# Reordering one GpSimd operation, starting F's products a batch later, and adding each diagonal in one VectorE operation

## The chip, the cores and the metric

The program runs on all 8 cores of one Trainium2 chip; every core runs the same instructions on its own arrangement of the data and nothing passes between cores. The metric is device time in microseconds, of the slowest core. Names of the engines: TensorE (PE, and PEld for its weight loads), VectorE (DVE), ScalarE (ACT), GpSimd (POOL), and SyncE (SP), which issues the DMAs.

## The reference, cut to what matters

A graph layer with batch norms, a residual and a layer norm, then eight Euler steps of a second graph layer, a residual and a layer norm. Shapes: x is 16 x 512 x 128, adj 512 x 512.

```python
deg = sum(A_norm, axis=0) + sum(A_norm, axis=1) - diagonal(A_norm)     # A_norm = adj + I
A_hat = A_norm * rsqrt(deg)[:, None] * rsqrt(deg)[None, :]
agg = einsum('nm,bmd->bnd', A_hat, x)
h = relu(batchnorm(agg @ W1.T + b1)); y = batchnorm(h @ W2.T + b2)     # statistics over all 16 batches
x1 = layernorm(x + y)
# second layer: h = x1 @ fc_in_w.T + fc_in_b, then 8 times h = h + dt * f
f = alph * 0.5 * (adj @ h - h) + h @ w_eff - h + x1                    # w_eff = w * clip(d) @ w.T
out = layernorm(x1 + h)
```

## The kernel before

Every core computes the first layer for all 16 batches (the batch norms need all of them) and the second for its own two. Every fp32 product is made of three fp32r products: each operand is split into a high part (ScalarE rounds it) and a low part (a subtraction on VectorE or GpSimd), and TensorE multiplies high by high, high by low and low by high (`split_mm`, L974).

**First stage, one pass of a loop per batch b = 0 to 15.** TensorE's queue holds, in this order: `aggregate(b)`, 12 products of 512 columns (the four node tiles of A_hat, X_hi or X_lo of batch b as weights), and `hidden(b - 1)`, 6 products of 512 columns (W1). A batch therefore is 18 products. Around each batch the other engines do this chain: VectorE `agg_scale(b)` (L729, PSUM times dinv_row into ag); ScalarE `agg_high(b)` (L470, ag_hi), then two `z_store` (L477), then `x_high(b + 2)` (L449, X_hi of the batch after next, into a ring of two); GpSimd `x_low(b + 2)` (L344, X_lo). `aggregate(b)` waits for X_lo of its batch. VectorE makes ag_lo (L733) and batch norm statistics (L737) in between.

**Side work laid into the batches**, all of it preparation of the second stage:
- R's powers, R^0 to R^8. `r_power(k)` on TensorE doubles them; `r_powers(k)` on VectorE copies them out (R_pow, L676, and R_hi, L677); `r_low(k)` on GpSimd writes R_lo (L332). `r_power(3)` stands on TensorE behind `hidden(1)` in batch 2 and needs `r_low(2)` (a 128x256 operation, R^3 and R^4).
- F's products, `f_mul(0)` to `f_mul(5)`: one per batch from batch F_FROM on, behind `hidden(b - 1)`; each is three products of 384 columns. `f_mul(0)` needs all of R_lo, that is `r_low(3)` (128x512, on GpSimd in batch 3 behind `pt_scale(3)`). `f_store(i)` on ScalarE (L486) takes each out of PSUM; G's sums on GpSimd begin in batch 8 and wait for the first three.
- P and its transpose. `pn_scale` (ScalarE, L492) and `pt_scale` (GpSimd, L348) make four tiles each; then `add_diagonal` on VectorE (L748) adds a scaled identity to the four diagonal 128x128 blocks, in batch 3 for Pn and in batch 4 for A_T; `p_high` and `pt_high` on ScalarE and `pn_low` and `pt_low` on GpSimd split the results. P's square is taken on TensorE behind the last batch.

VectorE's `split_fb` (L719 to L722) stands in batch 0: b_32, b_hi, b_lo and f_lo, each 128x128, and behind it `agg_scale(1)` (L729).

The order on each engine is the order of the code, in queues that run in order; semaphores are the only link between them. There is no scheduler.

**Second stage** (about 93 to 130 us): batch norm, relu and the W2 products. **Third** (to the end): layer norm of the own batches, the powers, the output.

Of the kernel before, what the change touches and what calls it, by code (L numbers as in the profile page):

```python
# [19 lines left out]
ALU = mybir.AluOpType  # L20
ACT = mybir.ActivationFunctionType
# [3 lines left out]
P = 128  # L25
EPS = 1e-5
STEPS = 8
DT = 1.0 / STEPS
LEVELS = STEPS // 2
GE = "sem-ge"  # L30
# [12 lines left out]
def gnn_core(nc, x, adj_t, adj, vectors, weights, out):  # L43
    B = x.shape[0]
    D = P
    T = adj.shape[1]
    N = T * P
# [8 lines left out]
    with ExitStack() as ctx:  # L56
# [3 lines left out]
        def at(name, kb, shape, dt=F32):  # L60
            return nc.alloc_sbuf_tensor_at(name, shape, dt, offset=base + int(kb * 1024))


        zT = at("zT", 0, [P, FH, B, N])

        V_hi = at("V_hi", 0, [P, 2, T, OWN, D], F32R)
# [37 lines left out]
        h_lo = [at(f"h_lo{i}", kb, [P, 3, N], F32R) for i, kb in enumerate((128, 136, 152))]  # L104
        SLOTS = len(h_hi)

        A_T = at("A_T", 144, [P, T, N])
        xy = at("xy", 144, [P, OWN, T, D])
        ag_32 = at("ag_32", 152, [P, 2, N])
        A_n = at("A_n", 156, [P, T, N])  # L110
        Pn_32 = at("Pn_32", 164, [P, T, N])

        P2_32 = at("P2_32", 164, [P, T, N])
        X_ring = at("X_ring", 172, [P, RING, N])
# [16 lines left out]
        ident = at("ident", 199.5, [P, P])  # L131
# [31 lines left out]
        b_hi = at("b_hi", 85.5, [P, P], F32R)  # L163
        b_lo = at("b_lo", 86, [P, P], F32R)
        g_tmp = at("g_tmp", 87.5, [P, 2, STEPS, D])
        assert base + 207.5 * 1024 <= nc.sbuf_usable_end

        def cols(k, n):
# [3 lines left out]
        al, c_n, c_d, c_dn, c_rs, c1 = (cols(32 + T * i, T) for i in range(6))  # L172
# [8 lines left out]
        def sem(name):  # L181
            return ctx.enter_context(nc.semaphore(name))
# [15 lines left out]
            "Ah_hi_ready", "Ah_ready", "dinv_row_mm", "dinv_row_ready"))  # L198
        al_ready, c_ready, c_row_mm, c_row_ready = (sem(n) for n in (
            "al_ready", "c_ready", "c_row_mm", "c_row_ready"))  # L200
        Pn_scaled, PT_scaled = sem("Pn_scaled"), sem("PT_scaled")
        g_scaled, g_added = sem("g_scaled"), sem("g_added")
        Pn_32_ready, Pn_hi_ready, Pn_ready, PT_32_ready, PT_hi_ready, PT_ready = (sem(n) for n in (
            "Pn_32_ready", "Pn_hi_ready", "Pn_ready", "PT_32_ready", "PT_hi_ready", "PT_ready"))
# [74 lines left out]
        SPLIT_PAIRS = range(1, PAIRS - 1)  # L279


        F_FROM, PN_FROM, PT_FROM = 4, 4, 5


        G_SHARES = {7: 6, 8: 6, 9: 6, 10: 6, 11: 6, 12: 3, 13: 3}
# [35 lines left out]
        def _(pool):  # L321
# [8 lines left out]
            def r_low(k):  # L330
                a, z = POWERS[k]
                pool.tensor_tensor(R_lo[:, a:z], R_pow[:, a:z], R_hi[:, a:z].bitcast(F32),  # L332
                                   ALU.subtract).wait_op(R_hi_ready, k + 1, GE).then_inc(R_ready, 1)
# [9 lines left out]
            def x_low(b):  # L343
                pool.tensor_tensor(X_lo[:, b % 2], x_tile(b), X_hi[:, b % 2].bitcast(F32), ALU.subtract).wait_op(  # L344
                    X_hi_ready, b + 1, GE).then_inc(X_split, 1)
# [22 lines left out]

            r_low(1)
            for b in range(B - 2):  # L370
                x_low(b + 2)
                if b == 1:
                    r_low(2)
                    pool.wait_ge(Ah_ready, T)
                    pool.wait_ge(c_row_ready, 1)
                    pt_scale(0)
                elif b == 2:
                    pt_scale(1)
                    pt_scale(2)
                elif b == 3:  # L380
                    pt_scale(3)
                    r_low(3)
                elif b in (PN_FROM, PN_FROM + 1):
                    pn_low(2 * (b - PN_FROM))
                    pn_low(2 * (b - PN_FROM) + 1)
                elif b in (PT_FROM + 1, PT_FROM + 2):
                    pt_low(2 * (b - PT_FROM - 1))
                    pt_low(2 * (b - PT_FROM - 1) + 1)
                for m in G_ADDS.get(b, ()):
                    if m == 0:  # L390
                        pool.wait_ge(F_evac, STEPS + 1)
                    g_add(m)
# [42 lines left out]
            part = y_out[:, T - 2, OWN - 1]  # L435
# [4 lines left out]
        def _(act):  # L440
# [48 lines left out]
            def pn_scale(tiles):  # L489

                for t in tiles:
                    act.activation(Pn_32[:, t], A_n[:, t], ACT.Copy, scale=c_n[:, t:t + 1]).then_inc(Pn_scaled, 1)  # L492

            terms = [(m, k) for m in range(STEPS) for k in range(STEPS - m)]

            def g_scale(count):
# [8 lines left out]
                del terms[:count]  # L505

            def p_high():
                act.wait_ge(Pn_32_ready, T)
                for t in range(T):
                    act.activation(Pn_hi[:, t], Pn_32[:, t], ACT.Copy).then_inc(Pn_hi_ready, 1)  # L510

            def pt_high():
                act.wait_ge(PT_32_ready, T)
                for t in range(T):
                    act.activation(PT_hi[:, t], A_T[:, t], ACT.Copy).then_inc(PT_hi_ready, 1)

# [12 lines left out]
            for b in range(B):  # L529
                if b < B - 1:  # L530
                    agg_high(b)
                if b >= 1:
                    for f in range(FH):
                        z_store(b - 1, f)
                if b + 2 < B:
                    x_high(b + 2)
                if F_FROM <= b < F_FROM + 6:
                    f_store(b - F_FROM)
                if b in (1, 2):
                    if b == 1:  # L540
                        act.wait_ge(c_ready, 1)
                        act.wait_ge(adj_in, 16)
                    pn_scale(range(2 * b - 2, 2 * b))
                if b == PN_FROM:
                    p_high()
                if b == PT_FROM:
                    pt_high()
                if b in G_SHARES:
                    g_scale(G_SHARES[b])
                if b == B - 1:  # L550
                    act.activation(G_hi[:], G_32[:], ACT.Copy).wait_op(g_added, STEPS, GE).then_inc(G_hi_ready, 1)
# [98 lines left out]
        def _(dve):  # L650
# [60 lines left out]
            dve.tensor_tensor(W2_lo[:], w2_raw, W2_hi[:].bitcast(F32), ALU.subtract).wait_op(  # L711
                W_hi_ready, 2, GE).then_inc(W_ready, 1)

            dve.tensor_scalar(c_d, al, -DT * 0.5, 1.0 - DT, ALU.mult, ALU.add)
            dve.tensor_scalar(c_dn, al, -DT, 1.0 - DT, ALU.mult, ALU.add)

            def split_fb():

# [22 lines left out]
                n = linked(dve.tensor_tensor(c_rs, rs, c_n, ALU.mult).wait_op(dve_link, c_link, GE))  # L741
                dve.tensor_tensor(c1, c_rs, c_d, ALU.add).wait_op(dve_link, n, GE).then_inc(c1_ready, 1)

            def add_diagonal(tile, factor, scaled, ready):

                for t in range(T):
                    part = tile[:, t, t * P:(t + 1) * P]
                    dve.scalar_tensor_tensor(out=part, in0=ident[:], scalar=factor[:, t:t + 1], in1=part, op0=ALU.mult,  # L748
                                             op1=ALU.add).wait_op(scaled, t + 1, GE).then_inc(ready, 1)

            def z_stats_psum(b, f):

# [2 lines left out]
            for b in range(B - 1):  # L755
                agg_scale(b)
                if b >= 2:
                    z_stats(b - 2, 1)
                agg_low(b)
                if b >= 1:  # L760
                    z_stats(b - 1, 0)
                if b == 0:
                    r_powers(2)
                    split_fb()
                if b == 2:
                    r_powers(3)
                if b == 3:
                    row_factor()
                if b == PN_FROM - 1:
                    add_diagonal(Pn_32, c_d, Pn_scaled, Pn_32_ready)  # L770
                if b == PT_FROM - 1:
                    add_diagonal(A_T, c_dn, PT_scaled, PT_32_ready)
            z_stats(B - 3, 1)
            agg_scale(B - 1)
            z_stats_psum(B - 2, 0)
# [121 lines left out]
            n = x_moments(1, range(0, 1))  # L897
# [397 lines left out]
```

## Time and profile before

| | before |
|---|---|
| time, median of 3 runs | 186.37 us (185.45 to 186.4) |
| the profiled execution's own time | 186.66 us |
| its span, slowest core (core 5) | 184.9 us |
| spans of the eight cores | 181.5 to 184.9 us |
| TensorE busy, of the span | 166.3 us (90%) |
| VectorE, ScalarE, GpSimd busy | 131.1, 105.5, 85.7 us |
| mean granted TensorE clock, core 5 | 1.000 |

Times in a timeline are from the start of the span. A row's idle time in square brackets is what its engine waited before it, and for whom; it counts from the end of the operation before, and for TensorE that end is modelled, later than the moment at which the next product could start. For TensorE, therefore, differences of starts are read.

### The profile page before, as it was taken

What the parts mean: (1) busy time and instruction counts of PE and PEld (TensorE: products, weight loads), DVE (VectorE), ACT (ScalarE), POOL (GpSimd) and SP (SyncE); (2) the same over time, 40 slices, a digit from 0 to 9 for tenths busy, and PEclk for the clock granted to TensorE, in tenths of its full rate; (3) what the DMA queues carried; (4) which work ended last, traced back from release to release, by engine and by line L of the source; (5) the groups of instructions that cost most, each with busy time, mean ns of one, the idle gap of its engine ahead of it and who ended that gap; (6) DMA issues with size and microseconds to landing.
All of it is one profiled execution on the core that took longest, in us unless ns stands there. A gap on an engine that the chain in (4) does not pass through costs nothing.

```text
span 184.9 us, 2546 instructions; the slowest of 8 cores (181.5 to 184.9 us)
## 1 busy us (share of the span) xinstructions
PE 166.3 (90%) x831; PEld 135.1 (73%) x831; DVE 131.1 (71%) x265; ACT 105.5 (57%) x228; POOL 85.7 (46%) x93
## 2 busy tenths in 40 slices
PE   4598997979999999999999989879798999999990
PEld 3467885857878888888666655457668999999980
DVE  0569268699958768776877999997897922424674
ACT  2577139517798887877389999900666311111323
POOL 3050126982689998878000564829489200000001
PEclk9999999999999999999999999999999999999999
DMA  4995021210122500000000000000000000000003
GB/s 78 305 344 154 0 59 44 75 57 0 57 57 60 159 12 2 2 0 4 0 0 0 0 0 0 2 4 0 0 0 0 4 0 0 4 0 0 0 4 113
DMA packets 3900, 7.38 MB, mean 40 GB/s; under 512 B 432, under 2 KB 1072, under 8 KB 3760
## 3 DMA queue, kind: packets, MB, share of 16 engines
q1 hardware_dynamic: 3888, 7.22, 13.4%
q8 instruction: 7, 0.11, 0.3%
q14 instruction: 5, 0.04, 0.1%
HBM read 6.69 MB, written 0.52 MB: 39 GB/s over the span
## 4 chain that ended last, share of the span: by engine, by line
PE 56%; DVE 21%; ACT 8%; issue 7%; POOL 3%; DMA 3%; SPq 0%; DVEq 0%; ACTq 0%; POOLq 0%
PE banks L974 51%; DVE h_lo L819 4%; ACT zT L560 3%; DMA vec<-vectors 3%; DVE h_hi L816 2%; DVE st L797 2%; DVE x L869 2%; PE banks L1118 2%; POOL X_lo L344 1%; POOL R_lo L332 1%; ACT sum_junk L454 1%; PE banks L1030 1%; ACT X_hi L449 1%; DVE st_y L951 1%; DVE x_lo L876 1%
## 5 line engine op out<-in xcount | busy, mean ns | idle before, releaser
L974 PE MATMUL banks<-Ah_hi,X_hi 128*128 128x512 f32 x64 | 26.3, 410 | 0.0
L974 PE MATMUL banks<-Ah_hi,X_lo 128*128 128x512 f32 x64 | 25.9, 405 | 0.0
L974 PE MATMUL banks<-Ah_lo,X_hi 128*128 128x512 f32 x64 | 25.9, 404 | 0.0
L344 POOL TENSOR_TENSOR X_lo<-X_ring,X_hi 128x512 fp32r<-128x512 f32 x12 | 15.7, 1306 | 17.2 <-ACT X_hi L449 17.2
L470 ACT ACTIVATE ag_hi<-ag 128x512 fp32r<-128x512 f32 x15 | 9.5, 634 | 18.7 <-DVE ag L729 18.7
L560 ACT ACTIVATE zT<-zT,small 128x1024 f32<-128x1024 f32 (+1 forms) x20 | 19.9, 1058 | 0.4 <-DVE small L791 0.4
L729 DVE TENSOR_TENSOR ag<-banks,dinv_row 128x512 f32<-128x512 f32 x16 | 11.0, 686 | 12.4 <-PE banks L974 9.4
L626 ACT ACTIVATE V_hi<-V 128x256 fp32r<-128x256 f32 x16 | 6.4, 419 | 22.6 <-DVE V L920 22.6
L477 ACT ACTIVATE zT<-banks 128x512 f32<-128x512 f32 x32 | 17.4, 591 | 3.3 <-DVE st L753 3.2
L737 DVE BATCH_NORM_STATS2 st<-zT 128x6 f32<-128x512 f32 x28 | 19.0, 681 | 0.0
L733 DVE TENSOR_TENSOR ag_lo<-ag,ag_hi 128x512 fp32r<-128x512 f32 x15 | 15.0, 1000 | 5.3 <-ACT ag_hi L470 4.3
L974 PE MATMUL banks<-V_hi,P_hi 128*128 128x256 f32 x64 | 18.1, 283 | 0.0
L974 PE MATMUL banks<-V_hi,P_lo 128*128 128x256 f32 x64 | 18.1, 283 | 0.0
L974 PE MATMUL banks<-V_lo,P_hi 128*128 128x256 f32 x64 | 18.1, 283 | 0.0
L436 POOL TENSOR_SCALAR y_out<-y_out,mv_y,rs_y 128x128 f32<-128x128 f32 x1 | 0.8, 786 | 36.5 <-DVE rs_y L953 36.5
L400 POOL TENSOR_TENSOR h_lo<-zT,h_hi 128x512 fp32r<-128x512 f32 x6 | 9.7, 1622 | 16.9 <-ACT h_hi L564 15.3
L920 DVE TENSOR_TENSOR V<-banks,ZB 128x256 f32<-128x256 f32 x12 | 4.9, 425 | 13.8 <-PE banks L974 13.8
L974 PEld LDWEIGHTS banks<-Ah_lo,X_hi 128*128 128x128 f32 x64 | 12.6, 197 | 2.9
L974 PEld LDWEIGHTS banks<-Ah_hi,X_hi 128*128 128x128 f32 x64 | 12.6, 197 | 2.8 <-POOL X_lo L344 0.3
L974 PEld LDWEIGHTS banks<-Ah_hi,X_lo 128*128 128x128 f32 x64 | 12.6, 197 | 2.4
L366 POOL TENSOR_TENSOR G<-G,g_tmp 128x384 f32<-128x384 f32 (+3 forms) x15 | 13.2, 895 | 0.3
L974 PE MATMUL banks<-h_hi,W_hi 128*128 128x512 f32 x22 | 12.7, 575 | 0.0
(204 smaller groups left out, 475.8 us busy)
## 6 DMA issues: line engine op xcount, KB each, us to landing
X_ring<-x SPq DMA_DIRECT2D x14, 256.0 KB, 2.9
A_T<-adj_t SPq DMA_DIRECT2D x4, 256.0 KB, 5.2
A_n<-adj SPq DMA_DIRECT2D x1, 1024.0 KB, 10.0
X_own<-x SPq DMA_DIRECT2D x2, 256.0 KB, 3.4
out<-y_out SPq DMA_DIRECT2D x4, 128.0 KB, 1.8
raw<-weights SPq DMA_DIRECT2D x1, 320.0 KB, 6.4
vec<-vectors SPq DMA_DIRECT2D x1, 73.5 KB, 5.1
```

The costliest lines, as they stand in the source:

```text
L344: pool.tensor_tensor(X_lo[:, b % 2], x_tile(b), X_hi[:, b % 2].bitcast(F32), ALU.subtract).wait_op(X_hi_ready, b + 1, GE).then_inc(X_split, 1)
L366: added = pool.tensor_tensor(G_32[:, slots], G_32[:, slots], g_tmp[:, m % 2, slots], ALU.add)
L400: pool.tensor_tensor(h_lo[j % SLOTS][:, 2], zT[:, 1, 2 * j + 1], h_hi[j % SLOTS][:, 2].bitcast(F32), ALU.subtract).wait_op(h_hi1, n + 1, G ...
L470: act.activation(ag_hi[:, b % 2], ag_32[:, b % 2], ACT.Copy).wait_op(ag32_ready, b + 1, GE).then_inc(ag_hi_ready, 1)
L477: act.activation(zT[:, f, b], z_bank(b, f), ACT.Copy).wait_op(z_done, FH * b + f + 1, GE).then_inc(z_stored, 1)
L560: act.activation(z, z, ACT.Relu, bias=t1[:, f:f + 1], scale=s1[:, f:f + 1]).then_inc(h_ready, 1)
L626: act.activation(V_hi[:, i % 2, t], V_32[:, t], ACT.Copy).wait_op(V_sum, T * i + t + 1, GE).then_inc(V_hi_ready, 1)
L729: dve.tensor_tensor(ag_32[:, b % 2], bank[b % 2], dinv_row[:], ALU.mult).wait_op(agg_done, b + 1, GE).then_inc(ag32_ready, 1)
L733: dve.tensor_tensor(ag_lo[:, b % 2], ag_32[:, b % 2], ag_hi[:, b % 2].bitcast(F32), ALU.subtract).wait_op(ag_hi_ready, b + 1, GE).then_inc ...
L737: return dve.bn_stats(st1[:, f, b], zT[:, f, b]).wait_op(z_stored, FH * b + f + 1, GE)
L819: dve.tensor_tensor(lo, z, hi.bitcast(F32), ALU.subtract).wait_op(h_hi0, j + 2, GE).then_inc(h_lo0, 1)
L974: done = pe.matmul(dst, w, m, start=begin, stop=end, skip_group_check=shared)
```

## The change

Three edits. (1) On GpSimd, `r_low(2)` stands ahead of `x_low(3)` in batch 1. (2) F_FROM is 5: the six F products and their six stores on ScalarE move one batch on, to batches 5 to 10. (3) ScalarE writes four scaled identities into a new tile eye_d in batch 2 (for Pn) and four in batch 3 (for A_T), each 128x128; VectorE then adds each diagonal in one `tensor_tensor` over a strided view of the four blocks (128 partitions x 4 blocks x 128, 640 elements apart) instead of four `scalar_tensor_tensor`. That operation waits for all four scaled tiles and for the four identities. Nothing else of ScalarE's, VectorE's, SyncE's or TensorE's order moves, and no DMA is added.

```diff
+            both = at(name, kb, [P, T * (N + P)])
+            return (both[:, 0:T * N].rearrange("p (t n) -> p t n", t=T),
+                    both[:].rearrange("p (t n) -> p t n", t=T)[:, :, 0:P])
...
-        F_FROM, PN_FROM, PT_FROM = 4, 4, 5
+        F_FROM, PN_FROM, PT_FROM = 5, 4, 5
...
             for b in range(B - 2):
+                if b == 1:
+                    r_low(2)
                 x_low(b + 2)
                 if b == 1:
-                    r_low(2)
                     pool.wait_ge(Ah_ready, T)
...
+            def eye_scale(copy, factor):
+
+                if copy == 0:
+                    act.wait_ge(c_d_ready, 2)
+                for t in range(T):
+                    scaled = act.activation(eye_d[:, copy, t], ident[:], ACT.Copy, scale=factor[:, t:t + 1])
+                scaled.then_inc(eye_scaled, 1)
...
             def p_high():
-                act.wait_ge(Pn_32_ready, T)
+                act.wait_ge(Pn_32_ready, 1)
...
+                if b == PN_FROM - 2:
+                    eye_scale(0, c_d)
+                if b == PT_FROM - 2:
+                    eye_scale(1, c_dn)
...
-            def add_diagonal(tile, factor, scaled, ready):
-
-                for t in range(T):
-                    part = tile[:, t, t * P:(t + 1) * P]
-                    dve.scalar_tensor_tensor(out=part, in0=ident[:], scalar=factor[:, t:t + 1], in1=part, op0=ALU.mult,
-                                             op1=ALU.add).wait_op(scaled, t + 1, GE).then_inc(ready, 1)
+            def add_diagonal(copy, blocks, scaled, ready):
+
+                dve.wait_ge(scaled, T)
+                dve.tensor_tensor(blocks, blocks, eye_d[:, copy], ALU.add).wait_op(eye_scaled, copy + 1, GE).then_inc(
+                    ready, 1)
```

The first place is on GpSimd, from batch 0 to batch 2. The row R_lo of 128x256 is `r_low(2)`; rows X_lo are `x_low`, rows A_T with c_row are `pt_scale`. Before:

```order
L344 TENSOR_TENSOR X_lo<-X_ring,X_hi 128x512 x2
L332 TENSOR_TENSOR R_lo<-R_pow,R_hi 128x256
L348 TENSOR_TENSOR A_T<-A_T,c_row 128x512
L344 TENSOR_TENSOR X_lo<-X_ring,X_hi 128x512
L348 TENSOR_TENSOR A_T<-A_T,c_row 128x512 x2
```

And of the change (its line numbers differ by the added lines):

```order
L352 TENSOR_TENSOR X_lo<-X_ring,X_hi 128x512
L340 TENSOR_TENSOR R_lo<-R_pow,R_hi 128x256
L352 TENSOR_TENSOR X_lo<-X_ring,X_hi 128x512
L356 TENSOR_TENSOR A_T<-A_T,c_row 128x512
L352 TENSOR_TENSOR X_lo<-X_ring,X_hi 128x512
```

The 128x256 operation has moved from behind X_lo of batch 3 to between X_lo of batch 2 and X_lo of batch 3.

The second place is on TensorE, at the end of batch 4: the last products of `hidden(3)` (weights W, data ag), `f_mul(0)` (f_hi, f_lo), and the first of `aggregate(5)`. Before:

```order
L974 MATMUL banks<-ag_hi,W_hi 128x512
L974 MATMUL banks<-ag_hi,W_lo 128x512
L974 MATMUL banks<-ag_lo,W_hi 128x512
L974 MATMUL banks<-R_hi,f_hi 128x384
L974 MATMUL banks<-R_lo,f_hi 128x384
L974 MATMUL banks<-R_hi,f_lo 128x384
L974 MATMUL banks<-Ah_hi,X_hi 128x512
```

And of the change, the same place:

```order
L994 MATMUL banks<-ag_hi,W_hi 128x512
L994 MATMUL banks<-ag_hi,W_lo 128x512
L994 MATMUL banks<-ag_lo,W_hi 128x512
L994 MATMUL banks<-Ah_hi,X_hi 128x512
L994 MATMUL banks<-Ah_hi,X_lo 128x512
L994 MATMUL banks<-Ah_lo,X_hi 128x512
```

The three F products have moved 18 products on, to the end of batch 5, and so has each later F product by a batch.

## Rows read from the trace of the kernel before

**Rows 1.** Head of the page, slowest core

```profile
span 184.9 us, 2546 instructions; the slowest of 8 cores (181.5 to 184.9 us)
```

**Rows 2.** Busy time by stretch: start:end, length, then each engine

```profile
42.00:92.50 50.50, 50.46 (x221) 41.24 (x222) 39.07 (x54) 38.62 (x108) 37.17 (x34) 1.00 0.11 32
```

**Rows 3.** TensorE's waits by releaser: total us, times, longest

```profile
PE banks L974 <- POOL R_lo L332: 2.9, 2, 1.7
```

**Rows 4.** Timeline of TensorE: start us, length us, operation, idle before

```profile
29.38 0.39 PE L974 MATMUL banks<-ag_hi,W_lo 128*128 128x512 f32 x1
...
29.60 0.39 PE L974 MATMUL banks<-ag_lo,W_hi 128*128 128x512 f32 x1
...
31.23 0.50 PE L974 MATMUL banks<-R_hi 128*128 128x512 f32 x1 [1.24 <-POOL R_lo L332]
...
32.03 0.40 PE L974 MATMUL banks<-Ah_hi,X_hi 128*128 128x512 f32 x1
...
39.98 0.39 PE L974 MATMUL banks<-ag_lo,W_hi 128*128 128x512 f32 x1
...
42.02 0.41 PE L974 MATMUL banks<-R_hi,f_hi 128*128 128x384 f32 x1 [1.66 <-POOL R_lo L332]
...
42.62 0.39 PE L974 MATMUL banks<-Ah_hi,X_hi 128*128 128x512 f32 x1
...
51.73 0.34 PE L974 MATMUL banks<-R_hi,f_lo 128*128 128x384 f32 x1
...
52.08 0.50 PE L974 MATMUL banks<-Ah_hi,X_hi 128*128 128x512 f32 x1
```

**Rows 5.** The same view of TensorE on core 6

```profile
38.35 0.41 PE L974 MATMUL banks<-R_hi,f_hi 128*128 128x384 f32 x1 [1.66 <-POOL R_lo L332]
```

**Rows 6.** Timeline of GpSimd, same columns

```profile
18.11 0.91 POOL L332 TENSOR_TENSOR R_lo<-R_pow,R_hi 128x128 fp32r<-128x128 f32 x1 [5.40 <-DVE R_hi L677]
...
29.21 1.28 POOL L344 TENSOR_TENSOR X_lo<-X_ring,X_hi 128x512 fp32r<-128x512 f32 x1 [3.85 <-ACT X_hi L449]
...
30.46 0.72 POOL L332 TENSOR_TENSOR R_lo<-R_pow,R_hi 128x256 fp32r<-128x256 f32 x1
...
37.89 1.31 POOL L344 TENSOR_TENSOR X_lo<-X_ring,X_hi 128x512 fp32r<-128x512 f32 x1 [1.25 <-ACT X_hi L449]
...
40.46 1.30 POOL L332 TENSOR_TENSOR R_lo<-R_pow,R_hi 128x512 fp32r<-128x512 f32 x1
...
50.73 1.30 POOL L344 TENSOR_TENSOR X_lo<-X_ring,X_hi 128x512 fp32r<-128x512 f32 x1 [1.67 <-ACT X_hi L449]
```

**Rows 7.** Timeline of VectorE, same columns

```profile
18.61 0.43 DVE L714 TENSOR_SCALAR small<-small 128x4 f32<-128x4 f32 x1
...
24.98 0.41 DVE L677 TENSOR_SCALAR R_hi<-banks 128x256 fp32r<-128x256 f32 x1
...
25.31 0.28 DVE L719 TENSOR_SCALAR b<-ident,vec 128x128 f32<-128x128 f32 x1
...
25.62 0.23 DVE L720 CAST b_hi<-b 128x128 fp32r<-128x128 f32 x1
...
26.29 0.68 DVE L729 TENSOR_TENSOR ag<-banks,dinv_row 128x512 f32<-128x512 f32 x1
...
37.97 4.21 DVE L748 SCALAR_TENSOR_TENSOR Pn<-ident,small,Pn 128x128 f32<-128x128 f32 x4
...
44.69 3.20 DVE L748 SCALAR_TENSOR_TENSOR A_T<-ident,small,A_T 128x128 f32<-128x128 f32 x4
```

**Rows 8.** Timeline of ScalarE, same columns

```profile
27.01 0.63 ACT L470 ACTIVATE ag_hi<-ag 128x512 fp32r<-128x512 f32 x1 [3.02 <-DVE ag L729]
...
28.50 0.63 ACT L449 ACTIVATE X_hi<-X_ring 128x512 fp32r<-128x512 f32 x1
...
58.80 1.34 ACT L502 ACTIVATE g_tmp<-R_pow 128x128 f32<-128x128 f32 x6
```

**Rows 9.** One line's operations on VectorE: duration ns min/median/max

```profile
L733 DVE TENSOR_TENSOR ag_lo<-ag,ag_hi x15: 691/876/1561, 23.5 to 86.8; 128x512 fp32r<-128x512 f32 x15
```

More of the change, by code:

```diff
@@ L61, in at, with tiles_and_blocks @@
             return nc.alloc_sbuf_tensor_at(name, shape, dt, offset=base + int(kb * 1024))
+        def tiles_and_blocks(name, kb):
+            both = at(name, kb, [P, T * (N + P)])
+            return (both[:, 0:T * N].rearrange("p (t n) -> p t n", t=T),
+                    both[:].rearrange("p (t n) -> p t n", t=T)[:, :, 0:P])
         zT = at("zT", 0, [P, FH, B, N])
@@ L105, in gnn_core @@
         SLOTS = len(h_hi)
-        A_T = at("A_T", 144, [P, T, N])
+        A_T, A_T_blocks = tiles_and_blocks("A_T", 144)
         xy = at("xy", 144, [P, OWN, T, D])
@@ L110, in gnn_core @@
         A_n = at("A_n", 156, [P, T, N])
-        Pn_32 = at("Pn_32", 164, [P, T, N])
+        Pn_32, Pn_32_blocks = tiles_and_blocks("Pn_32", 164)
         P2_32 = at("P2_32", 164, [P, T, N])
@@ L165, in gnn_core @@
         g_tmp = at("g_tmp", 87.5, [P, 2, STEPS, D])
+        eye_d = at("eye_d", 87.5, [P, 2, T, P])
         assert base + 207.5 * 1024 <= nc.sbuf_usable_end
@@ L200, in gnn_core @@
             "al_ready", "c_ready", "c_row_mm", "c_row_ready"))
-        Pn_scaled, PT_scaled = sem("Pn_scaled"), sem("PT_scaled")
+        Pn_scaled, PT_scaled, c_d_ready, eye_scaled = (sem(n) for n in (
+            "Pn_scaled", "PT_scaled", "c_d_ready", "eye_scaled"))
         g_scaled, g_added = sem("g_scaled"), sem("g_added")
@@ L512, in pt_high @@
             def pt_high():
-                act.wait_ge(PT_32_ready, T)
+                act.wait_ge(PT_32_ready, 1)
                 for t in range(T):
@@ L712, in _ @@
                 W_hi_ready, 2, GE).then_inc(W_ready, 1)
-            dve.tensor_scalar(c_d, al, -DT * 0.5, 1.0 - DT, ALU.mult, ALU.add)
-            dve.tensor_scalar(c_dn, al, -DT, 1.0 - DT, ALU.mult, ALU.add)
+            dve.tensor_scalar(c_d, al, -DT * 0.5, 1.0 - DT, ALU.mult, ALU.add).then_inc(c_d_ready, 1)
+            dve.tensor_scalar(c_dn, al, -DT, 1.0 - DT, ALU.mult, ALU.add).then_inc(c_d_ready, 1)
             def split_fb():
@@ L769, in _ @@
                 if b == PN_FROM - 1:
-                    add_diagonal(Pn_32, c_d, Pn_scaled, Pn_32_ready)
+                    add_diagonal(0, Pn_32_blocks, Pn_scaled, Pn_32_ready)
                 if b == PT_FROM - 1:
-                    add_diagonal(A_T, c_dn, PT_scaled, PT_32_ready)
+                    add_diagonal(1, A_T_blocks, PT_scaled, PT_32_ready)
             z_stats(B - 3, 1)
```

## The prediction

> **What bounds the kernel now.** I read the head of the page first: a span of 184.9 us on the slowest core [rows 1]; that execution's own time was 186.66 us, so 1.76 us lie around the span. The table of busy time by stretch comes next: from 42 to 92.5 us TensorE is busy 50.46 of 50.50 us [rows 2], so in those batches only TensorE's own work counts, and the other engines' only where one comes late. TensorE's waits by releaser then name what comes late: GpSimd's R_lo, twice, 2.9 us together [rows 3]. The timeline shows where, and there starts are to be read. Products of 512 columns follow each other in 0.227 us (29.38, 29.60; over a batch of 18 that is 4.09 us) [rows 4].
> - Stall A, ahead of `r_power(3)`: the last product of `hidden(1)` starts at 29.60, so the next could start at 29.83; it starts at 31.23 [rows 4].
> - Stall B, ahead of `f_mul(0)`: 39.98, so 40.21 was possible; it is 42.02, and these three take 0.60 us (to 42.62) where 3 x 0.17 (384/512 of 0.227) = 0.51 is usual [rows 4]. Core 6 shows the same wait of 1.66 us [rows 5]; all eight cores do, within 0.1 us.
> - Stall C, ahead of `aggregate(7)`: 51.73 + 0.17 = 51.90 was possible, 52.08 it is [rows 4], because X_lo of batch 7 ended at 50.73 + 1.30 = 52.03 [rows 6].
>
> Why R_lo is late: `r_low(2)` ran at 30.46, directly behind X_lo of batch 3 (29.21 to 30.49) [rows 6], though R_hi, its last input, was written at 24.98 + 0.41 = 25.39 [rows 7], and GpSimd stood idle 3.85 us ahead of 29.21 [rows 6]. `r_low(3)` ran from 40.46 to 41.76 [rows 6].
>
> **The change, part by part.**
>
> *`r_low(2)` first.* It can start at about 25.45 and ends 0.72 later, 26.17 [rows 6]: stall A's releaser is 3.7 us ahead of need. `r_power(3)` then starts at 29.83 and its three products end at 29.83 + 3 x 0.227 = 30.51. What is late next is X_lo of batch 3: undisturbed it ends at 30.49 [rows 6], and TensorE could go on at about 30.53. So 32.03 [rows 4] becomes 30.53: 1.50 us at most.
>
> But the operation now runs beside VectorE's `split_fb` (25.31, 25.62) and just ahead of `agg_scale(1)` at 26.29 [rows 7]. VectorE and GpSimd hold each other up: a 128x4 operation of VectorE that began at 18.61 took 0.43 us and ended at 19.04, when GpSimd's R_lo, in flight from 18.11 for 0.91 us, ended at 19.02; and four additions of 128x128 took 4.21 us beside three GpSimd operations on end [rows 6, 7]. So b_hi, due at 25.62, is to be held until GpSimd's 26.17: 0.55 us. Bounds: 0 if VectorE's four operations keep GpSimd out instead, 0.72 if the whole GpSimd operation falls in. I take 0.5, near the upper end, because b_hi and b_lo each wait for the one before them and leave gaps in which GpSimd gets in.
>
> The Trainium skill, page "SBUF — State Buffer", section "Who interferes with whom", says that issue order decides who blocks: whichever of the two comes first has the shared port for its whole instruction. By it, b_32 at 25.31 is ahead of R_lo at 25.45 and would hold GpSimd back, but b_hi at 25.62 comes after; its sum lies between 0 and 0.55 us, as mine does.
>
> The delay passes on one for one. agg_scale(1) starts at 26.29; ScalarE's ag_hi at 27.01 waited for it, X_hi of batch 3 at 28.50 stands in a back-to-back row behind that, X_lo follows at 29.21 [rows 6 to 8]. So X_lo of batch 3 ends at 30.49 + 0.5 = 30.99, `aggregate(3)` starts at 31.04, and its first product takes 0.11 longer, as the first one behind a wait does (0.50 us at 31.23 and 52.08 against 0.39 [rows 4]). Worth of this edit: 32.03 - 31.04 - 0.11 = **0.88 us**.
>
> *F from batch 5.* All of batches 3 and 4 on TensorE now shift with `aggregate(3)`, about 0.9 us ahead, and `r_low(3)` no longer has to be there at the end of batch 4 but one batch, 4.09 us, later. By the new order batch 5 ends at 31.15 + 3 x 4.09 = 43.4. `r_low(3)` comes behind X_lo of batch 5 and `pt_scale(3)`; that X_lo started at 37.89 [rows 6], now about 37.0, so R_lo is whole at about 40.9, 2.5 us ahead of need. Stall B goes, with nothing in its place: (42.02 - 40.21) + (0.60 - 0.51) = **1.90 us**. The six F products are the same work in other batches; the sixth lies in batch 10. On ScalarE, `f_store` leaves batch 4 and joins `g_scale` in batch 10, 3 activations of 0.2 each, under TensorE's 4.09.
>
> *The diagonals.* Four operations of 4.21 us and four of 3.20 us [rows 7] become one each. The trace of before has no such strided operation. Nearest is ag_lo, two SBUF inputs, 128x512: 0.69 us alone, 1.56 us at most beside GpSimd [rows 9]. The bounds are 0.69 and 4.2 us (held as long as the four were); I take 1.5 us, since one operation meets one GpSimd operation. VectorE thus gains 2.7 and 1.7 us. Whether it reaches TensorE is told by the chain of a batch: from agg_scale(1) at 26.29 to X_lo's end at 30.49 it takes 4.20 us [rows 6, 7], while from the end of `aggregate(b)` to the start of `aggregate(b + 2)` TensorE has 6 + 12 + 6 products, 24 x 0.227 = 5.45 us. So agg_scale may be some 1.1 us late (1.6 us with an F product between) before TensorE waits. With the diagonal from about 37.1 to 38.7, agg_scale(4), possible at 38.1, is 0.6 late: hidden. The second lies about 41.4 to 43.0, and makes agg_scale(5) 0.8 late: hidden too. Stall C, which is of this kind, goes: 0.18 + 0.11 = **0.29 us**.
>
> *The identities.* Eight activations of 128x128. Six like them took 1.34 us [rows 8], so four take 0.9 us. The first four end at about 34.8, with agg_scale(3) done at about the same time; the second four lie behind X_hi of batch 5, where ScalarE waits for VectorE. Cost 0; without that cover 0.9 us each against the 1.1 us of slack.
>
> **Sum.** 0.88 + 1.90 + 0.29 = 3.07 us. Own time 186.66 - 3.07 = 183.6 us, span 181.8 us. The median of the runs is 0.29 us below the profiled execution: 186.37 - 3.07 = **183.3 us**. Behind batch 7 everything waits for TensorE's batches or for what they feed, with no input that comes by a clock of its own, so the whole shift reaches the end. All cores wait alike, so the slowest core has it too.
>
> **Rivals.**
> 1. *VectorE is not held by the early R_lo.* For it: while VectorE had operations of W_lo back to back, GpSimd's 128x128 R_lo took 0.91 us, so GpSimd can be the one that waits [rows 6]. Against it: the held operation at 18.61 [rows 7]. Worth 0.5 us more: 3.57, 182.8 us.
> 2. *The slack is eaten.* A diagonal held through two GpSimd operations (2.7 us) and the identities uncovered (0.9 us): agg_scale(4) 0.6 + 1.2 + 0.9 = 2.7 late against 1.6, stall 1.1 us: gain 2.0, 184.4 us.
> 3. *Each single addition is held as long as the four were, 4.2 us.* agg_scale(4) is then 3.3 late, TensorE waits 3.3 - 1.6 = 1.7 us; the same in the next batch 4.2 + 0.6 against 1.6, some 2.7 us. Together 4.4 against 3.07: slower by 1.3, 187.7 us. It decides from 4.0 us of new stalls, gain and 0.93 us of threshold together. For it: the 4.21 us of before [rows 7]; against it: those were four operations with a GpSimd one between each, and no single one of 512 elements took over 1.56 us [rows 9].
> 4. *It does not do what it says.* TensorE meets another late input at the same places, so that both stalls stay and only C goes: 186.1 us. Against it: X_lo of batch 3 was done at 30.49, and is the only other input due then.
>
> **How the numbers follow.** A measurement of this kernel tells a difference of about 0.5%, 0.93 us, from none. Forecast (gain 2.6 to 3.3 us) 0.60; rival 1 0.17; rival 2 0.13; rival 3 0.04; rival 4 0.04; 0.02 for what I have not thought of. The range reaches from rival 1 less 0.4 of spread (the three runs lie within 0.95 us) to rival 2 with 0.2: 182.4 to 184.6 us. Faster 0.92, same 0.04, slower 0.04.
>
> **What would show it.** R_lo of 128x256 at about 25.5 on GpSimd; b_hi or its neighbour of over 0.5 us; no wait for R_lo on TensorE; a wait of about 0.5 us for X_lo ahead of `aggregate(3)`, `f_mul(0)` at about 43; one addition of 0.7 to 1.6 us in each of batches 3 and 4; TensorE unbroken from there. Wrong would be a wait for X_lo, ag_hi or ag_lo in batches 5 to 9, an addition over 2 us, or a span shortened by less than the stalls that went, which would put the loss into the second or third stage.

## The result: 184.66 us, 1.1% faster, two thirds of the forecast gain

| | before | changed |
|---|---|---|
| median, 7 runs each | 186.18 us (185.45 to 186.78) | 184.66 us (183.57 to 185.14) |
| ratio, 95% interval | | 0.9892 (0.9861 to 0.9923) |
| span of the profiled execution | 184.9 us | 183.1 us |
| first stage, median of the eight cores | 71.76 us | 69.79 us |
| rest, from the first stage's end to the end of the span | 91.96 us | 92.05 us |

The ratio is a gain of 2.0 us (1.4 to 2.6); the medians differ by 1.5 us. The fourth row of the table is the sharper measure, used from here on: **the first stage**, from the start of dinv_row on ScalarE to the first batch norm aggregation on VectorE. The start of dinv_row itself varies from 17.4 to 21.6 us over the cores and kernels, with the arrival of the inputs; what follows repeats within some 0.1 us on most cores. On the changed kernel's slowest core (core 3) it is the difference of these two starts, 90.93 - 21.16 = 69.77 us:

```profile
21.16 0.60 ACT L544 ACTIVATE dinv_row<-banks 128x512 f32<-128x512 f32 x1 [3.40 <-PE banks L1018]
```

```profile
90.93 1.02 DVE L801 BATCH_NORM_AGGREGATE small<-st 128x2 f32<-128x96 f32 x2
```

The stage became 1.97 us shorter where 3.07 was forecast, and the rest of the program did not change. TensorE's waits by releaser, changed kernel; the second row answers to [rows 3], and its 0.3 us lies at 13.0 us, ahead of `r_power(1)`:

```profile
PE banks L994 <- POOL X_lo L352: 0.9, 2, 0.6
...
PE banks L994 <- POOL R_lo L340: 0.3, 1, 0.3
```

Both long waits for R_lo are gone. In TensorE's timeline (start, length, operation) the rows that answer to [rows 4] are `r_power(3)`, `aggregate(3)`, then ag_lo's product in `hidden(4)`, `f_mul(0)`, and `aggregate(6)`:

```profile
29.66 0.39 PE L994 MATMUL banks<-R_hi 128*128 128x512 f32 x1
...
30.76 0.50 PE L994 MATMUL banks<-Ah_hi,X_hi 128*128 128x512 f32 x1 [0.25 <-POOL X_lo L352]
...
41.98 0.39 PE L994 MATMUL banks<-ag_hi,W_lo 128*128 128x512 f32 x1
...
42.34 0.50 PE L994 MATMUL banks<-ag_lo,W_hi 128*128 128x512 f32 x1
...
42.67 0.39 PE L994 MATMUL banks<-ag_hi,W_hi 128*128 128x512 f32 x1
...
43.37 0.33 PE L994 MATMUL banks<-R_hi,f_hi 128*128 128x384 f32 x1
...
43.72 0.34 PE L994 MATMUL banks<-R_hi,f_lo 128*128 128x384 f32 x1
...
44.68 0.50 PE L994 MATMUL banks<-Ah_hi,X_hi 128*128 128x512 f32 x1 [0.62 <-POOL X_lo L352]
...
45.01 0.40 PE L994 MATMUL banks<-Ah_hi,X_lo 128*128 128x512 f32 x1
```

`r_power(3)` starts at 29.66, one product behind `hidden(1)`, with no wait. `aggregate(3)` waits for X_lo and starts 9.60 us after dinv_row; the forecast was 31.04 - 21.41 = 9.63. `f_mul(0)` follows at once. But two waits are new. ag_lo's product starts at 42.34 where 41.98 + 0.23 = 42.21 was possible, and the one behind it 0.33 later and not 0.23: 0.23 us. And `aggregate(6)` starts at 44.68 where 43.72 + 0.17 = 43.89 was possible, again with 0.10 more behind it (45.01): 0.89 us. Together 1.12 us, and 3.07 - 1.12 = 1.95, the measured 1.97.

VectorE's timeline, which answers to [rows 7], shows where they come from: b_hi, agg_scale(1), agg_scale(3), ag_lo(3), row_factor's two operations (L762, a multiplication, and L763, an addition), the Pn addition, agg_scale(4), the A_T addition:

```profile
25.38 0.67 DVE L741 CAST b_hi<-b 128x128 fp32r<-128x128 f32 x1
...
26.49 0.68 DVE L750 TENSOR_TENSOR ag<-banks,dinv_row 128x512 f32<-128x512 f32 x1
...
34.22 0.68 DVE L750 TENSOR_TENSOR ag<-banks,dinv_row 128x512 f32<-128x512 f32 x1
...
35.60 1.41 DVE L754 TENSOR_TENSOR ag_lo<-ag,ag_hi 128x512 fp32r<-128x512 f32 x1
...
37.53 0.92 DVE L762 TENSOR_TENSOR small<-small 128x4 f32<-128x4 f32 x1
...
38.48 1.21 DVE L763 TENSOR_TENSOR small<-small 128x4 f32<-128x4 f32 x1
...
39.61 0.68 DVE L768 TENSOR_TENSOR Pn<-Pn,eye_d 128x512 f32<-128x512 f32 x1
...
40.22 0.68 DVE L750 TENSOR_TENSOR ag<-banks,dinv_row 128x512 f32<-128x512 f32 x1
...
42.81 0.67 DVE L768 TENSOR_TENSOR A_T<-A_T,eye_d 128x512 f32<-128x512 f32 x1
```

And GpSimd's, which answers to [rows 6]: R_lo of 128x256, X_lo of batch 5, pt_scale(3), R_lo of 128x512, X_lo of batch 6:

```profile
25.22 0.74 POOL L340 TENSOR_TENSOR R_lo<-R_pow,R_hi 128x256 fp32r<-128x256 f32 x1
...
37.13 1.29 POOL L352 TENSOR_TENSOR X_lo<-X_ring,X_hi 128x512 fp32r<-128x512 f32 x1 [0.68 <-ACT X_hi L458]
...
38.38 1.29 POOL L356 TENSOR_TENSOR A_T<-A_T,c_row 128x512 f32<-128x512 f32 x1
...
39.63 1.82 POOL L340 TENSOR_TENSOR R_lo<-R_pow,R_hi 128x512 fp32r<-128x512 f32 x1
...
43.13 1.50 POOL L352 TENSOR_TENSOR X_lo<-X_ring,X_hi 128x512 fp32r<-128x512 f32 x1 [1.68 <-ACT X_hi L458]
```

b_hi took 0.67 us and not 0.23 and ended at 26.05, just behind GpSimd's R_lo at 25.96. The additions took 0.68 and 0.67 us, hardly held at all. What was held were `row_factor`'s two operations of 128x4: 0.92 us, ending at 38.45 as GpSimd's X_lo ended at 38.42; then 1.21 us, ending at 39.69 as pt_scale(3) ended at 39.67. In the kernel before the same two took 0.14 and 0.16 us on core 5: the first came in GpSimd's idle 1.25 us ahead of 37.89 [rows 6], the second just as that time ended:

```profile
37.72 0.14 DVE L741 TENSOR_TENSOR small<-small 128x4 f32<-128x4 f32 x1
...
37.89 0.16 DVE L742 TENSOR_TENSOR small<-small 128x4 f32<-128x4 f32 x1
```

(On that core dinv_row started at 21.41.)

```profile
21.41 0.60 ACT L527 ACTIVATE dinv_row<-banks 128x512 f32<-128x512 f32 x1 [3.96 <-PE banks L998]
```

How close that was is seen on core 2 of the kernel before, where the second began 0.01 us behind X_lo and waited for the whole of it. VectorE, then GpSimd:

```profile
35.47 1.30 DVE L742 TENSOR_TENSOR small<-small 128x4 f32<-128x4 f32 x1
```

```profile
35.46 1.29 POOL L344 TENSOR_TENSOR X_lo<-X_ring,X_hi 128x512 fp32r<-128x512 f32 x1 [1.23 <-ACT X_hi L449]
```

So in the changed kernel agg_scale(4) started at 40.22, when its product had been done since about 37.9. The chain of 4.20 us behind it would have ended X_lo of batch 6 at 44.42. It ended at 43.13 + 1.50 = 44.63: X_lo took 1.50 us and not 1.29, beside the A_T addition, which had begun before it, at 42.81. The same turned-round case is R_lo of 128x512, 1.82 us where it took 1.30 before [rows 6]: the Pn addition had begun 0.02 us ahead of it. So 0.2 us of the wait of 0.89 us is likely the change's own second addition, holding GpSimd. TensorE's row at 44.68 follows on X_lo's end.

### The profile page after: what moved, and what is told of

Its sections match the earlier page's. It is cut to its first block, busy times and chain, and to the rows that moved or that the text cites. A ratio compares the mean times of both kernels' runs of the same rounds, so it can differ in the third digit from the quotient of the medians.

```text
span 183.1 us, 2551 instructions; the slowest of 8 cores (180.0 to 183.1 us)
## 1 busy us (share of the span) xinstructions
PE 165.0 (90%) x831; PEld 133.8 (73%) x831; DVE 127.5 (70%) x259; ACT 107.8 (59%) x236; POOL 85.7 (47%) x93
## 4 chain that ended last, share of the span: by engine, by line
PE 55%; DVE 22%; ACT 10%; issue 9%; POOL 2%; DVEq 0%; ACTq 0%; POOLq 0%
PE banks L994 48%; DVE h_lo L839 4%; ACT zT L581 4%; DVE h_hi L836 2%; DVE st L817 2%; ACT zT L486 2%; PE banks L1138 2%; DVE x L889 1%; PE banks L1024 1%; ACT Pn L501 1%; PE banks L1050 1%; DVE st_y L971 1%; ACT x_hi L625 1%; DVE x_lo L896 1%; DVE st_x L873 1%
## 5 line engine op out<-in xcount | busy, mean ns | idle before, releaser
L994 PE MATMUL banks<-Ah_hi,X_hi 128*128 128x512 f32 x64 | 25.8, 404 | 0.9 <-POOL X_lo L352 0.9
L994 PE MATMUL banks<-Ah_lo,X_hi 128*128 128x512 f32 x64 | 25.2, 394 | 0.0
L994 PE MATMUL banks<-Ah_hi,X_lo 128*128 128x512 f32 x64 | 25.1, 393 | 0.0
L352 POOL TENSOR_TENSOR X_lo<-X_ring,X_hi 128x512 fp32r<-128x512 f32 x12 | 15.7, 1312 | 14.0 <-ACT X_hi L458 14.0
L486 ACT ACTIVATE zT<-banks 128x512 f32<-128x512 f32 x32 | 17.4, 591 | 3.3 <-DVE st L773 3.2
L994 PEld LDWEIGHTS banks<-Ah_lo,X_hi 128*128 128x128 f32 x64 | 12.1, 190 | 2.7
L374 POOL TENSOR_TENSOR G<-G,g_tmp 128x384 f32<-128x384 f32 (+3 forms) x15 | 12.7, 868 | 0.6 <-issue 0.3
```

The lines of the kernel that those rows point to most:

```text
L374: added = pool.tensor_tensor(G_32[:, slots], G_32[:, slots], g_tmp[:, m % 2, slots], ALU.add)
L486: act.activation(zT[:, f, b], z_bank(b, f), ACT.Copy).wait_op(z_done, FH * b + f + 1, GE).then_inc(z_stored, 1)
L994: done = pe.matmul(dst, w, m, start=begin, stop=end, skip_group_check=shared)
```

## Experiments

Nine kernels, each compared by the first stage on the eight cores of one execution. e3 and e6 were timed six times. The others have one time each, which does not tell apart what differs by less than 1 us: e1 184.23 us, e2 183.03, e4 186.54, s1 186.69, s2 186.43, s3 187.49, e5 186.73.

**e1: row_factor out of the way.** Its two operations stand directly behind c_dn, where GpSimd is idle.

```diff
             dve.tensor_scalar(c_dn, al, -DT, 1.0 - DT, ALU.mult, ALU.add).then_inc(c_d_ready, 1)
+            dve.wait_ge(c_d_ready, 2)
+            n = linked(dve.tensor_tensor(c_rs, rs, c_n, ALU.mult).wait_op(dve_link, c_link, GE))
+            dve.tensor_tensor(c1, c_rs, c_d, ALU.add).wait_op(dve_link, n, GE).then_inc(c1_ready, 1)
...
-                if b == 3:
-                    row_factor()
```

> The changed kernel, with row_factor's two 128x4 operations moved on VectorE from batch 3 to just behind c_dn, where GpSimd is idle. Measured by the first stage: from the start of dinv_row on ScalarE to the first batch norm aggregation on VectorE, median of eight cores; 71.76 us before, 69.79 us with the change. Theory (the two tiny operations are held by GpSimd for 0.92 and 1.21 us and make agg_scale(4) late): the addition for Pn ends about 1 us or more earlier, TensorE's waits ahead of aggregate(6) (0.79 us plus 0.1) and inside hidden(4) (0.13 plus 0.1) vanish, stage 68.7 us. Rival (ScalarE's identities or p_high make X_hi of batch 6 late): the wait ahead of aggregate(6) stays over 0.4 us, stage 69.4 us or more.

Measured: 68.70 us (68.67 to 68.89 on the eight cores), 1.09 less than the changed kernel. From 24 us to the end of the stage, the only wait that TensorE's timeline names on any core is the 0.25 us ahead of `aggregate(3)`. VectorE now:

```profile
37.97 1.45 DVE L767 TENSOR_TENSOR Pn<-Pn,eye_d 128x512 f32<-128x512 f32 x1
...
39.34 0.68 DVE L754 TENSOR_TENSOR ag<-banks,dinv_row 128x512 f32<-128x512 f32 x1
```

The Pn addition now meets GpSimd in row_factor's place and takes 1.45 us, near the 1.5 that the prediction had for it, and TensorE never waits for what follows on it. The theory holds to 0.1 us. The rival, that ScalarE's work makes X_hi late, is excluded: it would have left a wait of over 0.4 us ahead of `aggregate(6)`, and none is named there.

**e2: split_fb out of R_lo's way.** The four 128x128 operations stand ahead of agg_scale(0).

```diff
+            split_fb()
+
             def agg_scale(b):
...
                     r_powers(2)
-                    split_fb()
```

> The changed kernel, with split_fb's four 128x128 operations moved on VectorE ahead of agg_scale(0), away from the early R_lo. Theory (b_hi held by R_lo passes its delay on to X_lo of batch 3): agg_scale(1) starts 4.7 us or less behind dinv_row instead of 5.3, the 0.25 us idle ahead of aggregate(3) goes, and what comes later moves with it, since the waits ahead of aggregate(6) hang on the same chain: stage 69.79 - 0.5 = 69.3 us. Rival (the delay is eaten by row_factor's wait, which ends with the same GpSimd operations only if those do not move): stage 69.7 us or more.

Measured: 68.78 us (68.73 to 69.39). agg_scale(1) starts 24.49 - 20.59 = 3.90 us behind dinv_row on core 6, the wait ahead of `aggregate(3)` is gone, and the one ahead of `aggregate(6)` is 0.47 us and not 0.62. It brought 1.01 us where I had expected 0.5: at `aggregate(3)` 0.42 + 0.10 (30.76 in place of 30.34, and the slower start), ag_lo's 0.23, and 0.15 of the last wait, 0.90 together. The later waits were for chains that began earlier too; I had left them as they were. Direction right, size half of what it is.

**e3: both.**

> The changed kernel with both moves: row_factor and split_fb early. Theory: the two losses add, 69.79 - 1.1 - 0.5 = 68.2 us for the first stage, 3.5 us less than before, and a time of 186.2 - 3.5 = 182.7 us, ratio 0.981. Rival (one of them was covered by the other, or a third late input comes forward as soon as the two are gone): 68.7 us or more, ratio 0.984 or more.

Measured: median 182.58 us (182.21 to 183.31), ratio 0.981 (0.9772 to 0.9849). The first stage was 68.02 to 68.06 us on three cores, but 68.6 to 69.0 on the other five, so its median is 68.68 us, at the rival's edge and not at 68.2. Those five had a wait at `hidden(0)`; e2, which has split_fb at the same place, had it on three cores (69.1 to 69.4 us). Core 2 of e3, TensorE, then VectorE (row_factor, split_fb, agg_scale(0)):

```profile
23.13 0.50 PE L992 MATMUL banks<-ag_hi,W_hi 128*128 128x512 f32 x1 [0.16 <-ACT ag_hi L479]
...
23.86 0.50 PE L992 MATMUL banks<-ag_lo,W_hi 128*128 128x512 f32 x1
```

```profile
20.47 0.16 DVE L739 TENSOR_TENSOR small<-small 128x4 f32<-128x4 f32 x1
...
20.75 0.28 DVE L744 TENSOR_SCALAR b<-ident,vec 128x128 f32<-128x128 f32 x1
...
21.73 0.68 DVE L756 TENSOR_TENSOR ag<-banks,dinv_row 128x512 f32<-128x512 f32 x1
```

On core 2 agg_scale(0) came at 21.73, 1.88 us behind dinv_row (19.85), because six operations stood in front; on core 3 it came at 21.15, 0.70 behind it (20.45). The difference goes with TensorE's pace in `aggregate(0)`: on core 3 most of its 512-column products followed each other in 0.43 us and VectorE had finished before dinv_row came; on core 2 they followed in 0.23 us. An early place is free only on the cores that are slow there. On three cores the stage is 0.2 us below the expected 68.2, and a third late input took more than that back on five. The two gains as measured, 1.09 and 1.01, do not add up even there: by e6 below only 69.79 - 68.04 = 1.75 us of waits were left to gain, since both moves shorten the same wait ahead of `aggregate(6)`.

**e6: a better place for split_fb**, between agg_scale(1) and agg_low(1); row_factor early as in e1.

```diff
                 if b >= 2:
                     z_stats(b - 2, 1)
+                if b == 1:
+                    split_fb()
                 agg_low(b)
...
                     r_powers(2)
-                    split_fb()
```

> The changed kernel with row_factor just behind c_dn, as in e3_both_early, but split_fb between agg_scale(1) and agg_low(1), where VectorE waits 0.7 us for ag_hi. In e3_both_early the first stage took 68.0 us on three cores and 68.6 to 69.0 us on five, those whose TensorE had reached its higher clock before aggregate(0) was done and then waited for ag_hi(0), because split_fb stood ahead of agg_scale(0). Theory: with split_fb behind agg_scale(1) that wait shrinks to what row_factor alone makes (0.3 us at most), stage 68.0 to 68.4 us on all cores, and the time 182.4 us, ratio 0.979. Rival (split_fb in its new place is held by R_lo and delays ag_lo(1) into hidden(1), or the wait for ag_hi(0) comes from row_factor's operations): stage 68.6 us or more on most cores, time no better than 182.6 us.

Measured: the first stage 68.04 us (68.02 to 68.23 on all eight cores), the time 182.55 us (181.60 to 182.94), ratio 0.9783 (0.9732 to 0.9835). From 24 us to the end of the stage TensorE's timeline names no wait on any core. The operations in their new place, on core 1:

```profile
24.94 0.68 DVE L754 TENSOR_TENSOR ag<-banks,dinv_row 128x512 f32<-128x512 f32 x1
...
25.54 0.39 DVE L744 TENSOR_SCALAR b<-ident,vec 128x128 f32<-128x128 f32 x1
...
26.63 0.68 DVE L758 TENSOR_TENSOR ag_lo<-ag,ag_hi 128x512 fp32r<-128x512 f32 x1
```

The first is held for 0.1 us (0.39 and not 0.28) by what is left of R_lo, and agg_scale(1) stands ahead of it. 71.76 - 68.04 = 3.72 us: all three stalls of before (by differences of starts 3.69 us), and nothing new. This version beats both kernels (its ratio to before lies below the changed kernel's, and the intervals do not meet); against e3 they overlap, and only the first stage tells them apart.

**The edits one by one.** e4 is the change without the third edit, s1, s2 and s3 are the kernel before with one edit each.

e4 and e5 have the old `add_diagonal` back:

```diff
-                dve.wait_ge(scaled, T)
-                dve.tensor_tensor(blocks, blocks, eye_d[:, copy], ALU.add).wait_op(eye_scaled, copy + 1, GE).then_inc(
-                    ready, 1)
+                for t in range(T):
+                    part = tile[:, t, t * P:(t + 1) * P]
+                    dve.scalar_tensor_tensor(out=part, in0=ident[:], scalar=factor[:, t:t + 1], in1=part, op0=ALU.mult,
+                                             op1=ALU.add).wait_op(scaled, t + 1, GE).then_inc(ready, 1)
```

> The changed kernel without its third edit: R_lo early and F from batch 5, but the four scalar_tensor_tensor per diagonal and no identities. Theory (each of the four meets GpSimd): the Pn diagonal ends 1.5 us or more later than with one addition, X_lo of batch 6 is late by as much more, stage 71.3 us, so the other two edits bring 0.5 us alone. Rival (the single addition saves VectorE time that nothing waits for): stage within 0.3 us of 69.79.

s1 is e4 with F from batch 4, s2 is e4 with the old order on GpSimd, s3 is the changed kernel with both:

```diff
-        F_FROM, PN_FROM, PT_FROM = 5, 4, 5
+        F_FROM, PN_FROM, PT_FROM = 4, 4, 5
...
-                if b == 1:
-                    r_low(2)
                 x_low(b + 2)
                 if b == 1:
+                    r_low(2)
```

> The kernel before with the first edit alone: r_low(2) ahead of x_low(3); F from batch 4 and four additions per diagonal as before. First stage 71.76 us before. Theory (f_mul(0) still waits for R_lo of 128x512 in batch 4, and what stall A gives is taken back there except as far as that operation comes earlier): 71.2 us. Rival (the edits add up, this one 0.9 us): 70.9 us or less.

> The kernel before with the second edit alone: F from batch 5. Theory (behind the wait for R_lo stands agg_scale(4), late by the four additions of 4.2 us; hidden(4) and aggregate(6) meet ag_hi and X_lo instead): the 1.9 us of stall B shrink to 0.3, stage 71.5 us, with waits of some 0.5 us for ag_hi and 1.0 us for X_lo. Rival (the edits add up, this one 1.9 us): 69.9 us.

> The kernel before with the third edit alone: one addition per diagonal, identities on ScalarE. Theory (both waits for R_lo stay, VectorE's gain is hidden behind them): stage 71.8 us, waits for R_lo of 1.2 and 1.7 us as before. Rival (the edits add up, this one as much as it brings on top of the other two, 2.4 us): 69.4 us.

| kernel | first stage, median us | against before |
|---|---|---|
| before | 71.76 | |
| s1: R_lo early | 71.60 | -0.16 |
| s2: F from batch 5 | 72.34 | +0.58 |
| s3: one addition | 71.88 (73.43 to 73.45 on three cores) | +0.12 |
| e4: R_lo early, F from batch 5 | 72.18 | +0.42 |
| e5: e4, row_factor early | 71.77 | +0.01 |
| all three | 69.79 | -1.97 |
| e1: all three, row_factor early | 68.70 | -3.06 |
| e6: e1 and split_fb moved | 68.04 | -3.72 |

Singly the edits add up to +0.54 us, together they take 1.97 away. The third decides: without it the other two lose 0.42, with it they win 1.97, so it is worth 2.4 us there and nothing alone. For e4 I had expected 71.3 us, a gain of 0.5 for the first two edits; it was 72.18, a loss of 0.42. The rivals of s1 to s3, that gains add up, are out by 0.7 to 2.5 us.

In s1 part of what `r_power(3)` gained turns into a longer wait at `f_mul(0)`, as expected. TensorE on core 0, where dinv_row started at 19.53:

```profile
39.48 0.41 PE L991 MATMUL banks<-R_hi,f_hi 128*128 128x384 f32 x1 [1.92 <-POOL R_lo L340]
...
50.06 0.50 PE L991 MATMUL banks<-Ah_hi,X_hi 128*128 128x512 f32 x1 [0.41 <-POOL X_lo L352]
```

`f_mul(0)` starts 39.48 - 19.53 = 19.95 us behind dinv_row, and before 42.02 - 21.41 = 20.61: 0.66 us are still gained there. They are lost ahead of `aggregate(7)`: X_lo of batch 7 follows on VectorE's additions, which came hardly sooner, and ends at 48.72 + 1.29 - 19.53 = 30.48 us against 52.03 - 21.41 = 30.62 before. By starts TensorE waits 0.5 us longer there than in stall C. That leaves 0.16 us, where 0.5 was expected.

In s3 stall C is gone, as the third edit was to do, but the wait for R_lo ahead of `f_mul(0)` is 2.0 us and not the expected 1.7; the one takes back the other, and 0.12 more.

In s2 each idle time is near what I had expected, 0.5 us for ag_hi and 1.0 for X_lo. But they count from modelled ends, and smaller waits for ag_lo lie between them. By starts the new waits come to 2.7 us on core 0, more than stalls B and C together, and the stage is 0.8 us above the expected 71.5. TensorE on core 7: ag_hi(4) ahead of `hidden(4)`, X_lo ahead of `aggregate(6)` and `aggregate(7)`:

```profile
42.25 0.50 PE L990 MATMUL banks<-ag_hi,W_hi 128*128 128x512 f32 x1 [0.63 <-ACT ag_hi L478]
...
45.23 0.50 PE L990 MATMUL banks<-Ah_hi,X_hi 128*128 128x512 f32 x1 [0.53 <-POOL X_lo L352]
...
50.81 0.50 PE L990 MATMUL banks<-Ah_hi,X_hi 128*128 128x512 f32 x1 [0.38 <-POOL X_lo L352]
```

The same in e4, the first wait longer (1.26 us at 42.49 on core 3), with agg_scale(4) behind row_factor held and four additions of 2.25 us.

**e5: row_factor early, four additions.**

> The first two edits with row_factor early, and the four additions per diagonal as before. With row_factor in its old place this combination took 72.17 us for the first stage. Theory (whatever of VectorE's stands there with two SBUF inputs is held once per operation by GpSimd, so the four additions now meet X_lo, pt_scale and R_lo one after another in place of row_factor's two): little comes back, 71.7 us. Rival (row_factor's wait is worth 1.1 us wherever it is removed): 71.1 us or less.

Measured: 71.77 us, 0.41 less than e4. The Pn additions, which took 2.25 us in e4, behind row_factor, now began earlier and took 3.90:

```profile
37.26 3.90 DVE L764 SCALAR_TENSOR_TENSOR Pn<-ident,small,Pn 128x128 f32<-128x128 f32 x4
...
41.08 0.68 DVE L750 TENSOR_TENSOR ag<-banks,dinv_row 128x512 f32<-128x512 f32 x1
```

GpSimd was busy without a gap from 36.86 to 40.75, with three operations that end at 38.15, 39.45 and 40.75. The additions began 0.40 us behind the first and ended at 41.16, 0.4 us behind the last: as if three of the four waited for one GpSimd operation each and the fourth ran free (the profile gives the four as one row). Which operations of VectorE's stand there does not matter. Their number does, as far as GpSimd has operations on end: row_factor's move is worth 1.09 us with one addition behind it, 0.41 with four.

## Why the prediction was right, and where it was wrong

The gain of 2.0 us lies outside the forecast's 2.6 to 3.3 us, to which the prediction gave 0.60, and at that of rival 2, to which it gave 0.13. The median of 184.66 us lies 0.06 above the upper end of its range, 184.6. And one of its own signs of being wrong came about: waits for ag_lo and X_lo in batches 5 and 6.

- **Stalls A, B and C as the bound, found by differences of starts.** Right: they come to 3.69 us, and e6, with nothing in their place, is 3.72 us shorter; the prediction's upper sum (rival 1) was 3.57.
- **`r_low(2)` first, 0.88 us.** Right in mechanism and size. b_hi held until R_lo's end, agg_scale(1) 0.45 us later (26.49 - 21.16 = 5.33 against 26.29 - 21.41 = 4.88; forecast 0.5), `aggregate(3)` at 9.60 us for 9.63. Rival 1 is excluded on all cores, and the rule of the Trainium skill, page "SBUF — State Buffer", section "Who interferes with whom", that issue order decides who blocks, fits: b_hi came 0.16 us behind R_lo (25.38, 25.22) and waited for the whole of it. That b_32 would hold R_lo back, which the prediction also drew from this rule, is not seen: R_lo took 0.74 us for 0.72.
- **F from batch 5, 1.90 us.** Right as to the wait, with R_lo later than thought: R_lo was whole at 39.63 + 1.82 = 41.45, `f_mul(0)` wanted it at 43.37. But it was not as independent as the sum had it: s2 and e4 show that the edit uncovers the next late input.
- **The diagonals.** The additions took 0.68 us and not 1.5. "agg_scale(4), possible at 38.1, is 0.6 late: hidden" is the step that failed: it was 2.3 us late (40.22 against about 37.9). The prediction looked for the hold-up in the operations that the change touches, and passed over the ones that stay where they are: row_factor's two of 128x4, 0.3 us together before, 2.1 us after. It had the Pn addition start 0.9 us sooner than before, 37.1 - 21.41 = 15.7 us behind dinv_row, and so carried row_factor in at its old length; it started at 39.61 - 21.16 = 18.45. e1 shows their part: 1.09 of the missing 1.10 us.
- **Why they were held only now.** GpSimd's X_lo of batch 5 moved 0.5 us ahead of VectorE's queue, to 15.97 us behind dinv_row from 16.48, while row_factor came at 16.37 and before at 16.31: VectorE did not get ahead since ag_lo(3) was itself held (1.41 us). The gap in GpSimd's work that row_factor had used was closed. That such an operation can be held was there to be read before: 1.30 us on core 2 (above), which the prediction did not look at.
- **The slack of 1.1 us, 1.6 with an F product.** Right to 0.1 to 0.2 us: unrounded it is 5.45 + 0.51 - 4.20 = 1.76, so a delay of 2.3 leaves 0.56 of wait, X_lo's own 0.21 makes it 0.77, and 0.79 was measured. The prediction had no term for the other way out of the same delay, ag_lo into `hidden(4)`: 0.23 us.
- **The identities, 0.9 us for four.** Too low, 1.28 us, with no effect: ag_hi(3) started at 34.93, and its input, agg_scale(3) at 34.22, had ended only at 34.90. ScalarE, changed kernel, the identities for Pn and ag_hi(3):

```profile
33.67 1.28 ACT L508 ACTIVATE eye_d<-ident,small 128x128 f32<-128x128 f32 x4
...
34.93 0.63 ACT L479 ACTIVATE ag_hi<-ag 128x512 fp32r<-128x512 f32 x1
```

- **Rival 2 (the slack is eaten)**, 2.0 us of gain, gave the size that came about, by luck: its mechanism, agg_scale(4) late past the slack, is the one that happened, but both causes that it named, a Pn addition of 2.7 us and identities without cover, did not. Rivals 3 and 4 did not occur.

## What to carry to other kernels

When a change shifts one engine's queue against another's and the two hold each other up, price every operation between the shifted ones and the critical one, also those of 128x4: here it counted how many of VectorE's operations with two SBUF inputs met a busy GpSimd, not how long they were; and a difference of 0.02 us in the starts decided which of the two engines waited. Operations that nothing waits for belong where the other engine is idle, not where their turn comes. And edits at one bottleneck are to be judged together: of three that win 2 us here, the best wins 0.16 us alone, and one loses 0.58.

## What the runs showed of the hardware beside this

**Tiny operations wait as long as large ones.** A 128x4 operation of 0.14 to 0.16 us took 0.92 and 1.21 us (changed kernel) and 1.30 us (core 2 before) beside GpSimd operations of 1.3 us.

**TensorE's clock fell behind a wait of 2 us.** In s3, the wait for R_lo ahead of `f_mul(0)` was 2.00 to 2.06 us on all cores. On cores 0, 1 and 4 the clock then went down; core 4, TensorE, and the busy time by stretch with the granted clock (third from the end):

```profile
41.23 0.41 PE L993 MATMUL banks<-R_hi,f_hi 128*128 128x384 f32 x1 [2.06 <-POOL R_lo L340]
...
42.53 0.43 PE L993 MATMUL banks<-Ah_hi,X_hi 128*128 128x512 f32 x1
...
42.76 0.63 PE L993 MATMUL banks<-Ah_hi,X_lo 128*128 128x512 f32 x1
...
43.18 0.63 PE L993 MATMUL banks<-Ah_lo,X_hi 128*128 128x512 f32 x1
```

```profile
41.30:42.30 1.00, 1.00 (x6) 0.91 (x7) 1.00 (x3) 0.28 (x3) 0.86 (x1) 1.00 0.00 0
...
42.30:45.90 3.60, 3.60 (x11) 2.87 (x10) 0.98 (x1) 2.47 (x7) 2.96 (x3) 0.56 0.21 73
...
46.20:50.00 3.80, 3.80 (x19) 3.22 (x18) 2.58 (x4) 2.91 (x8) 0.71 (x1) 1.00 0.00 0
```

Products 0.23 us apart became 0.43 us apart for about 3.5 us, the granted clock 0.56, that is mostly the lower of the two levels, 1.2 GHz. It cost 1.6 us on these cores (73.45 for 71.85 us). The same on core 7 in s1, behind a wait of 1.92 us, at a cost of 0.8 us (72.40 for 71.60). On the other cores of the same kernels the same wait left the clock alone, and in the kernel before, with waits of up to 1.69 us there, no core of the profiled execution fell. What sets these four cores apart stays open. I had not priced this: a wait on TensorE can cost more than its length.

**ScalarE takes longer with a scale per partition.** Four 128x128 activations with a scale from a tile took 1.28 us, 0.32 each; six with a constant 1.34, 0.22 each [rows 8].
